# Sensitivity tiles handled at spread positions, and expert weights split from the third chunk on, in an eight-core graph and expert layer kernel

## The chip, the cores and the metric

The kernel runs on all 8 cores of one Trainium2 chip. Each core has a matrix engine (TensorE, PE in the rows, with its weight loads as PEld), a vector engine (VectorE, DVE), an activation engine (ScalarE, ACT), GpSimd (POOL) and a sync engine (SyncE, SP) that issues the DMAs; 16 DMA engines move data between HBM and the core. The cores exchange nothing. The metric is the device time in microseconds of the slowest core.

## The reference

N = 4096 nodes with D = 128 features and one matrix adj of 4096 x 4096. Four stages follow each other, each with a residual:

```
ax = adj @ layernorm(x)  and  adj @ x2          # stage 1, two branches
h  = ax + (1 + eps) * ax;  3 x: h = relu(h @ W[i].T + b[i])
x  = x + concat(h1, h2) @ Wm.T + bm
x  = x + selected-half FFN(layernorm(x)) + layernorm(x)      # stage 2, top-k
w  = where(adj < 1, exp(-(1/adj - 1)**2 / (2*0.5*0.5)), 0)   # sensitivity
x  = x + w @ (layernorm(x) @ W + B)                          # stage 3
x  = x + MoE(layernorm(x)), 8 experts, top 2                 # stage 4
```

Every core computes all 4096 rows of stage 1 (its own 512 first) and of stage 2, but only its own 512 rows of stages 3 and 4. So it needs all of adj for stage 1, and for stage 3 only the sensitivity of the tiles of its own 512 columns of the transposed matrix.

## The kernel before

Matrix products keep fp32 precision by splitting both operands into a high and a low part and running three matmuls.

**The first pass.** Stage 1 runs in 8 chunks (c = 0 to 7, `NC`) of 512 output nodes; each has 16 positions (p = 0 to 15, `NU1`). Position p is one unit n = 16c + p: a raw tile of adj of 128 x 1024 (512 KB) is loaded by SP into one of four buffers (`raw`), ScalarE writes its high part (`hi`), the DVE the low part (`lo`), and TensorE runs 12 matmuls (`main1`). A raw tile's load waits until the low part of the unit four before it is done (`lo_ready`), and a high part waits until TensorE has finished the unit four before it (`unit_done`). SP thus stands about four units ahead of the DVE, and the DVE up to four ahead of TensorE. All engines run strict queues in the order in which the code is written.

Between the units of chunk c each engine does other work at fixed positions:

- the three layers of chunk c-1: TensorE runs them at positions 2, 5 and 8 (`LAYER_AT`) and the merge at 11. ScalarE reads the chunk's sums at 2 and the layers' outputs at 6, 9 and 12 (`layer_out`), and the DVE writes low parts: `sums_low` at 3 and `layer_low` at 7 and 10. The second layer of TensorE's position 5 needs `layer_low` of position 7.
- the norm, residual and router of chunk c-1 on the DVE, whose `scale` GpSimd computes at the end of the chunk.
- the sensitivity of the 16 tiles of this core, in chunks 1 to 6, in groups g = c-1 of three (`SENS`, slots s = 0 to 2 with a 512 KB buffer each; the last group has one). SP loads the tile, the DVE masks it (`mask`), ScalarE takes the logarithm (`logarithm`) and its negated exponential (`reciprocal`), the DVE squares (`square`), ScalarE takes the exponential (`sensitivity`), and SP stores the tile to HBM for stage 3. A slot's load waits for the store of the group before.
- the split of the 16 expert weight blocks (8 of W1, 8 of W2, 256 KB each) into high and low parts: SP loads a block (`load_raw_weights`, into `stage`), GpSimd splits it (`split_weights`, into `phi` and `plo`), and SP stores both (`store_parts`). `PARTS` says which blocks a chunk has. They are needed in stage 4 only.

After the pass the stored tiles and parts are loaded again, behind a wait for the last unit.

Of the kernel before, what the change touches and what calls it, by code (L numbers as in the profile page):

```python
# [23 lines left out]
def build_program(nc, adj_tiles, x_in, x2_in, wpack_in, rows_in, moe_w1_in, moe_w2_in, sens_dram, parts_dram, out, cols, first_cols, rows):  # L24
# [14 lines left out]
    NC = N // CW  # L39
    CT = CW // P  # L40
    U1 = 2
    NU1 = T // U1
# [9 lines left out]
    SB = 3  # L52
    SENS = [list(range(s, min(s + SB, NU1))) for s in range(0, NU1, SB)]
    NS = len(SENS)
    PARTS = {1: (0, 1, 2), 2: (3, 4), 3: (5, 6), 4: (7, 8), 5: (9, 10), 6: (11, 12, 13), 7: (14, 15)}
    EG = 2
    PARTS_IN_AT, PARTS_OUT_AT = {7: 0, 8: 1, 11: 2}, {10: 0, 12: 1, 14: 2}
    COUNT_FROM, COUNT_STEP = 16, 4
    LATE = CT * (NC - 4)
    LAYER_AT = (2, 5, 8)  # L60
# [12 lines left out]
    with ctx:  # L73
# [215 lines left out]
        def _(sp):  # L289

            def load_x(i):
                a, b = XG[i]
                sp.dma_start(XU[:, a:b, :], x_v[:, a:b, :]).then_inc(x_in_s[i], 16)
# [5 lines left out]
            def load_sens(g, s):  # L299
                if s < len(SENS[g]):  # L300
                    if g:

                        sp.wait_ge(sens_stored[s], 16 * g)
                    sp.dma_start(sens[s][:, :], adj_tiles[SENS[g][s], :, :]).then_inc(sens_in[s], 16)

            def store_sens(g, s):
                if s < len(SENS[g]):
                    sp.wait_ge(sens_ready, SENS[g][s] + 1)
                    sp.dma_start(sens_dram[SENS[g][s], :, :], sens[s][:, :]).then_inc(sens_stored[s], 16)
# [8 lines left out]
            def store_parts(i):  # L318
# [2 lines left out]
                sp.dma_start(parts_dram[0, i // E, :, m], phi[i % 2][:, :].bitcast(f32)).then_inc(parts_stored[i % 2], 16)  # L321
                sp.dma_start(parts_dram[1, i // E, :, m], plo[i % 2][:, :].bitcast(f32)).then_inc(parts_stored[i % 2], 16)

            load_x(0)
            load_x2(0)
            for c in range(NC):
                for p in range(NU1):
                    n = c * NU1 + p
                    if n >= A1:

                        sp.wait_ge(lo_ready, n - (A1 - 1))
                    sp.dma_start(raw[n % A1][:, :], adj_tiles[n, :, :]).then_inc(adj_in[n % A1], 16)
# [12 lines left out]
                    if n == 7:
                        load_x2(4)
                    if n == 9:
                        sp.dma_start(rw[:, :], rows_in[0, :].partition_broadcast(P)).then_inc(rw_in, 16)
                    if n == 10:
                        sp.dma_start(wp1[:, :], wpack_in[:, 0:first_cols]).then_inc(wp_in, 16)  # L350
                        sp.dma_start(wp[:, :], wpack_in[:, first_cols:]).then_inc(wp_in, 16)
                    if p in (2, 3, 4) and 2 <= c <= NS + 1:
                        store_sens(c - 2, p - 2)
                    if p in (4, 5, 6) and 1 <= c <= NS:
                        load_sens(c - 1, p - 4)
                    if c and p in PARTS_IN_AT and PARTS_IN_AT[p] < len(PARTS[c]):
                        load_raw_weights(PARTS[c][PARTS_IN_AT[p]])
                    if c and p in PARTS_OUT_AT and PARTS_OUT_AT[p] < len(PARTS[c]):
                        store_parts(PARTS[c][PARTS_OUT_AT[p]])


            sp.wait_ge(unit_done, ALL1)
# [173 lines left out]
        def _(act):  # L536
# [94 lines left out]
                        act.wait_ge(m_ready, 6 * c - 6 + 2 * i + 2 - b)  # L631
                        act.activation(mhi[b], ms[:, b, :], ACT.Copy).then_inc(mhi_ready, 1)

            LOG_AT, RECIPROCAL_AT, LAYER_OUT_AT = {5: 0, 7: 1, 8: 2}, {10: 0, 11: 1, 13: 2}, {6: 0, 9: 1, 12: 2}

            def first_pass(c):
                for p in range(NU1):
                    hi(c, p)
                    if p == 0 and 2 <= c <= NS + 1:
                        sensitivity(c - 2, 2)  # L640
                    if p == 2:
                        sums_high(c)
                    if p in LAYER_OUT_AT:
                        layer_out(c, LAYER_OUT_AT[p])
                    if c <= NS:
                        if p in LOG_AT:
                            logarithm(c - 1, LOG_AT[p])
                        if p in RECIPROCAL_AT:
                            reciprocal(c - 1, RECIPROCAL_AT[p])
                        if p in (14, 15):  # L650
                            sensitivity(c - 1, p - 14)

            x2_high(0)
            hi(0, 0)
# [119 lines left out]
        def _(dve):  # L774
# [132 lines left out]
                    dve.wait_ge(mhi_ready, 6 * c - 6 + 2 * i + 2 - b)  # L907
                    dve.tensor_tensor(mlo[b], ms[:, b, :], mhi[b].bitcast(f32), ALU.subtract).then_inc(mlo_ready, 1)  # L908

            MASK_AT, SQUARE_AT, LAYER_LOW_AT = {4: 0, 5: 1, 6: 2}, {11: 0, 12: 1, 14: 2}, {7: 1, 10: 2}  # L910

            def first_pass(c):
                for p in range(NU1):
# [15 lines left out]
                        with_bias(c)  # L929
                    if p == 5 and c == NC - 1:  # L930
                        with_bias(NC)
                    if c <= NS:
                        if p in MASK_AT:
                            mask(c - 1, MASK_AT[p])
                        if p in SQUARE_AT:
                            square(c - 1, SQUARE_AT[p])
                    if p == (15 if c < NC - 1 else 13):
                        residual(c)
                        stats_of(c)
# [676 lines left out]
```

## Time and profile before

| what | value |
|---|---|
| time, median of 3 runs | 577.88 us (577.8 to 579.49) |
| time of the profiled execution | 580.41 us |
| its span on the slowest core (core 0) | 578.7 us |
| spans of the eight cores | 570.9 to 578.7 us |
| TensorE busy | 548.6 us (95%), 2461 matmuls |
| VectorE busy | 420.3 us (73%) |
| ScalarE busy | 349.9 us (60%) |
| GpSimd busy | 174.6 us (30%) |
| DMA, read and written | 102.03 MB and 17.04 MB, 206 GB/s over the span |

The span runs from the first to the last instruction of a core. The time is that of the whole execution and 1.7 us longer than the span. Matmuls are pipelined, so the start-to-start distance of two rows says more than a row's own length. On core 0 the first pass runs from about 10 to 425 us, and chunk 1 begins at about 67 us.

### The profile page before, as it was taken

The page shows a single profiled execution, that of the slowest core. Times are in us where ns is not written, and L with a number is a line of the kernel's source. Part 1 is how long each engine was busy: PE and PEld are TensorE (multiplying, and loading weights), DVE is VectorE, ACT ScalarE, POOL GpSimd, SP SyncE. Part 2 cuts the span into 40 slices and gives each one's busy share as a digit, 9 for nine tenths or more (in the row PEclk, how much of TensorE's full clock was granted, in tenths as well). Part 3 has the DMA queues.
Part 4 walks back from the last instruction along what each step waited for, and adds up shares of the span by engine and source line. Part 5 has one row for each costly group of instructions (what it writes and reads, how often), then busy time and mean ns, then how long its engine had stood idle before and what let it go on. Part 6 is the DMA issues. An engine that isn't in the chain of part 4 may idle for free.

```text
span 578.7 us, 7130 instructions; the slowest of 8 cores (570.9 to 578.7 us)
## 1 busy us (share of the span) xinstructions
PE 548.6 (95%) x2461; PEld 438.5 (76%) x2461; DVE 420.3 (73%) x793; ACT 349.9 (60%) x513; POOL 174.6 (30%) x171
## 2 busy tenths in 40 slices
PE   2788988999999999999999999999999999999997
PEld 2577876888888788888878888888866666887785
DVE  4374866768967977886896667675659878938896
ACT  4667566558657765865676565445326766637663
POOL 4777923004001200400220050040202331306784
PEclk9989997999999999999999999999999999999999
DMA  8966799888789859988986986676049701930000
GB/s 242 321 209 204 210 321 211 247 282 271 255 245 342 246 191 302 257 266 264 310 262 206 293 264 216 202 236 201 2 136 319 271 1 33 273 132 1 2 1 18
DMA packets 36868, 119.53 MB, mean 207 GB/s; under 512 B 3936, under 2 KB 4704, under 8 KB 36704
## 3 DMA queue, kind: packets, MB, share of 16 engines
q1 hardware_dynamic: 36832, 119.08, 65.9%
q8 instruction: 19, 0.31, 0.2%
q14 instruction: 17, 0.14, 0.1%
HBM read 102.03 MB, written 17.04 MB: 206 GB/s over the span
## 4 chain that ended last, share of the span: by engine, by line
PE 68%; DVE 15%; ACT 5%; POOL 4%; DMA 3%; issue 2%; SPq 0%; ACTq 0%; DVEq 0%; POOLq 0%
PE bank L1219 20%; PE bank L1221 19%; PE bank L1220 19%; DMA raw<-adj_tiles_dram 3%; PE bank L1264 3%; DVE alo L821 2%; PE bank L1297 2%; ACT ahi L560 2%; ACT hT L550 2%; PE bank L1396 2%; DVE XU L1097 1%; DVE mparts L908 1%; POOL rs_y L417 1%; POOL xlo L430 1%; PE bank L1254 1%
## 5 line engine op out<-in xcount | busy, mean ns | idle before, releaser
L821 DVE TENSOR_TENSOR alo<-raw,ahi 128x1024 fp32r<-128x1024 f32 x128 | 170.1, 1333 | 111.9 <-ACT ahi L560 111.4
L1219 PE MATMUL bank<-ahi,xhi 128*128 128x512 f32 x512 | 204.5, 399 | 18.0 <-DVE alo L821 17.3
L560 ACT ACTIVATE ahi<-raw 128x1024 fp32r<-128x1024 f32 x128 | 135.0, 1059 | 131.9 <-PE bank L1221 105.3
L1220 PE MATMUL bank<-alo,xhi 128*128 128x512 f32 x512 | 201.6, 394 | 0.0
L1221 PE MATMUL bank<-ahi,xlo 128*128 128x512 f32 x512 | 201.5, 394 | 0.0
L1219 PEld LDWEIGHTS bank<-ahi,xhi 128*128 128x128 f32 x512 | 97.7, 191 | 40.7 <-DVE alo L821 18.6
L1220 PEld LDWEIGHTS bank<-alo,xhi 128*128 128x128 f32 x512 | 97.7, 191 | 20.8 <-issue 0.7
L1221 PEld LDWEIGHTS bank<-ahi,xlo 128*128 128x128 f32 x512 | 97.3, 190 | 21.0
L484 POOL TENSOR_TENSOR phi<-stage,cp 128x512 fp32r<-128x512 f32 x16 | 22.5, 1403 | 134.7 <-DMA stage<-moe_w_dram 134.7
L460 POOL TENSOR_SCALAR rs_v<-mv 128x4 f32<-128x4 f32 x7 | 2.5, 357 | 145.0 <-DVE mv L860 145.0
L532 POOL TENSOR_TENSOR hlo<-hfull,hhi 128x512 fp32r<-128x512 f32 (+1 forms) x24 | 31.5, 1343 | 12.4 <-ACT hhi L733 12.3
L1396 PE MATMUL bank<-wt,VM 128*128 128x256 f32 x128 | 28.6, 380 | 1.1 <-ACT VM L693 1.1
L1297 PE MATMUL bank<-hT,wp 128*128 128x512 f32 x64 | 29.5, 599 | 0.0
L908 DVE TENSOR_TENSOR mparts<-ms,mparts 128x512 fp32r<-128x512 f32 x28 | 28.8, 1068 | 0.0
L629 ACT ACTIVATE ms<-bank,wp 128x512 f32<-128x512 f32 x42 | 27.6, 674 | 1.8 <-PE bank L1221 1.8
L1396 PEld LDWEIGHTS bank<-wt,VM 128*128 128x128 f32 x128 | 23.9, 190 | 5.2 <-issue 2.1
L486 POOL TENSOR_TENSOR plo<-stage,phi 128x512 fp32r<-128x512 f32 x16 | 26.1, 1632 | 1.3
L467 POOL TENSOR_TENSOR zp<-zT,zp 128x512 fp32r<-128x512 f32 x8 | 11.2, 1394 | 43.2 <-ACT zp L587 43.2
L596 ACT ACTIVATE hT<-bank,wp 128x512 f32<-128x512 f32 x32 | 19.9, 712 | 3.5 <-PE bank L1221 3.5
L1219 PE MATMUL bank<-mparts,gparts 128*128 128x512 f32 x42 | 17.5, 417 | 4.0 <-DVE mparts L908 3.8
L550 ACT ACTIVATE hT<-XU,nmr,rs_y 128x128 f32<-128x128 f32 x32 | 13.2, 484 | 12.0 <-POOL nmr L419 12.0
L838 DVE SCALAR_TENSOR_TENSOR sens<-sens 128x1024 f32<-128x1024 f32 x16 | 19.5, 1219 | 0.0
(231 smaller groups left out, 809.2 us busy)
## 6 DMA issues: line engine op xcount, KB each, us to landing
raw<-adj_tiles_dram SPq DMA_DIRECT2D x128, 512.0 KB, 6.1
sens<-adj_tiles_dram SPq DMA_DIRECT2D x16, 512.0 KB, 8.8
sens_dram<-sens SPq DMA_DIRECT2D x16, 512.0 KB, 6.7
wt<-sens_dram SPq DMA_DIRECT2D x8, 1024.0 KB, 11.5
stage<-moe_w_dram SPq DMA_DIRECT2D x16, 256.0 KB, 9.1
parts_dram<-phi SPq DMA_DIRECT2D x16, 256.0 KB, 5.1
parts_dram<-plo SPq DMA_DIRECT2D x16, 256.0 KB, 6.1
w1hi<-parts_dram SPq DMA_DIRECT2D x4, 512.0 KB, 21.3
```

What stands on the lines that cost most here:

```text
L486: pool.tensor_tensor(lo, src, hi.bitcast(f32), ALU.subtract).then_inc(wlo_ready, 1)
L532: pool.tensor_tensor(hlo[e % 2][:, k, h], hfull[e % 2][:, k, h], hhi[e % 2][:, k, h].bitcast(f32), ALU.subtract).then_inc(hlo_ready, 1)
L550: act.activation(hT[:, g % 4, k * D:(k + 1) * D], XU[:, t, :], ACT.Identity, bias=nmr[:, t:t + 1], scale=rs_y[:, t:t + 1]).then_inc(x1n_r, 1)
L560: act.activation(ahi[n % R1][:, :], raw[n % A1][:, :], ACT.Copy).then_inc(hi_ready, 1)
L629: act.activation(ms[:, b, :], bank[2 + b][:, :], ACT.Relu, bias=wp[:, a:a + 1]).then_inc(m_ready, 1)
L821: dve.tensor_tensor(alo[n % R1][:, :], raw[n % A1][:, :], ahi[n % R1][:, :].bitcast(f32), ALU.subtract).then_inc(lo_ready, 1)
L908: dve.tensor_tensor(mlo[b], ms[:, b, :], mhi[b].bitcast(f32), ALU.subtract).then_inc(mlo_ready, 1)
L1219: pe.matmul(dst, whi, mhi, start=start, stop=False)
L1220: pe.matmul(dst, whi, mlo, start=False, stop=False)
L1221: return pe.matmul(dst, wlo, mhi, start=False, stop=stop)
L1297: pe.matmul(down_bank(f)[:, :], wp1[:, a:a + D], hidden(f)[:, k, :], start=k == 0, stop=k == HB - 1).then_inc(down_done, 1)
L1396: last = pe.matmul(bank[(2, 0)[h]][:, HALF[h]], VM[:, i * CT + t, :], wt[i][:, t, HALF[h]], start=i == 0 and t == 0, stop=i == NC - 1 and ...
```

## The change

Three things move, all in tables of positions. No instruction's shape changes, and there are as many sensitivity operations and weight splits as before.

The positions of the sensitivity work were side by side, and are now counted as a unit number 16(g+1) + position, which may run into the next chunk. For slots 0, 1 and 2 of a group:

| step | engine | before | after |
|---|---|---|---|
| load | SP | 4, 5, 6 | 0, 5, 11 |
| mask | DVE | 4, 5, 6 | 1, 6, 12 |
| logarithm | ScalarE | 5, 7, 8 | 3, 8, 14 |
| reciprocal | ScalarE | 10, 11, 13 | 4, 10, 15 |
| square | DVE | 11, 12, 14 | 5, 11, 17 |
| exponential | ScalarE | 14, 15, 16 | 7, 13, 19 |
| store | SP | 18, 19, 20 | 13, 18, 24 |

The weight blocks leave chunk 1: chunks 1 to 7 had 3, 2, 2, 2, 2, 3, 2 blocks and have 0, 2, 2, 2, 3, 3, 4. SP loaded them at 7, 8, 11 and stored them at 10, 12, 14; now at 3, 7, 12 and 10, 15, 20, and in the last chunk at 2, 5, 8, 11 and 7, 10, 13, 15.

```diff
-    PARTS = {1: (0, 1, 2), 2: (3, 4), 3: (5, 6), 4: (7, 8), 5: (9, 10), 6: (11, 12, 13), 7: (14, 15)}
+    PARTS = {1: (), 2: (0, 1), 3: (2, 3), 4: (4, 5), 5: (6, 7, 8), 6: (9, 10, 11), 7: (12, 13, 14, 15)}
...
-    PARTS_IN_AT, PARTS_OUT_AT = {7: 0, 8: 1, 11: 2}, {10: 0, 12: 1, 14: 2}
+    PARTS_IN_AT = {c * NU1 + p: i for c in PARTS for i, p in zip(PARTS[c], (3, 7, 12) if c < NC - 1 else (2, 5, 8, 11))}
+    PARTS_OUT_AT = {c * NU1 + p: i for c in PARTS for i, p in zip(PARTS[c], (10, 15, 20) if c < NC - 1 else (7, 10, 13, 15))}
+    SENS_UNITS = [(g, s) for g in range(NS) for s in range(len(SENS[g]))]
+
+    def sens_at(positions):
+
+        return {NU1 * (g + 1) + positions[s]: (g, s) for g, s in SENS_UNITS}
...
+            LOAD_AT, STORE_AT = sens_at((0, 5, 11)), sens_at((13, 18, 24))
...
+            LOG_AT, RECIPROCAL_AT, WEIGHT_AT = sens_at((3, 8, 14)), sens_at((4, 10, 15)), sens_at((7, 13, 19))
...
+            MASK_AT, SQUARE_AT = sens_at((1, 6, 12)), sens_at((5, 11, 17))
...
+                    if c * NU1 + p in SQUARE_AT:
+                        square(*SQUARE_AT[c * NU1 + p])
+                    if c * NU1 + p in MASK_AT:
+                        mask(*MASK_AT[c * NU1 + p])
```

The code's line numbers after the change are six or seven higher (`layer_low` L908 is L914, the raw load L332 is L339).

SP's queue, from behind the load of the first layers' weights (chunk 0, position 11) on. Before:

```order
L332 DMA raw<-adj_tiles_dram 128x1024 [waits lo_ready] x10
L304 DMA sens<-adj_tiles_dram 128x1024
L332 DMA raw<-adj_tiles_dram 128x1024 [waits lo_ready]
L304 DMA sens<-adj_tiles_dram 128x1024
L332 DMA raw<-adj_tiles_dram 128x1024 [waits lo_ready]
L304 DMA sens<-adj_tiles_dram 128x1024
L332 DMA raw<-adj_tiles_dram 128x1024 [waits lo_ready]
L316 DMA stage<-moe_w_dram 128x512
L332 DMA raw<-adj_tiles_dram 128x1024 [waits lo_ready]
L316 DMA stage<-moe_w_dram 128x512
```

The same place of the changed kernel:

```order
L339 DMA raw<-adj_tiles_dram 128x1024 [waits lo_ready] x6
L310 DMA sens<-adj_tiles_dram 128x1024
L339 DMA raw<-adj_tiles_dram 128x1024 [waits lo_ready] x5
L310 DMA sens<-adj_tiles_dram 128x1024
L339 DMA raw<-adj_tiles_dram 128x1024 [waits lo_ready] x6
L310 DMA sens<-adj_tiles_dram 128x1024
L339 DMA raw<-adj_tiles_dram 128x1024 [waits lo_ready] x2
L315 DMA sens_dram<-sens 128x1024 [waits sens_ready]
```

The three sensitivity loads stood one raw tile apart with two weight stages behind them, and now have five and six raw tiles between them and no stage.

The DVE's queue in chunk 2, from the low part of position 1 on (VM is the norm, mparts behind bank sums_low, mparts behind ms layer_low). Before, the masks L838 stand at 4, 5 and 6:

```order
L864 TENSOR_SCALAR VM<-x,mv,rs_y 128x128 x4
L821 TENSOR_TENSOR alo<-raw,ahi 128x1024
L903 TENSOR_TENSOR mparts<-bank,mparts 128x512 x2
L821 TENSOR_TENSOR alo<-raw,ahi 128x1024
L838 SCALAR_TENSOR_TENSOR sens<-sens 128x1024
L821 TENSOR_TENSOR alo<-raw,ahi 128x1024
L838 SCALAR_TENSOR_TENSOR sens<-sens 128x1024
L821 TENSOR_TENSOR alo<-raw,ahi 128x1024
L838 SCALAR_TENSOR_TENSOR sens<-sens 128x1024
L821 TENSOR_TENSOR alo<-raw,ahi 128x1024
L908 TENSOR_TENSOR mparts<-ms,mparts 128x512 x2
```

After it, from the square L850 and mask L844 of position 1 on:

```order
L850 SCALAR_TENSOR_TENSOR sens<-sens 128x1024
L844 SCALAR_TENSOR_TENSOR sens<-sens 128x1024
L827 TENSOR_TENSOR alo<-raw,ahi 128x1024
L870 TENSOR_SCALAR VM<-x,mv,rs_y 128x128 x4
L827 TENSOR_TENSOR alo<-raw,ahi 128x1024
L909 TENSOR_TENSOR mparts<-bank,mparts 128x512 x2
L827 TENSOR_TENSOR alo<-raw,ahi 128x1024 x2
L850 SCALAR_TENSOR_TENSOR sens<-sens 128x1024
L827 TENSOR_TENSOR alo<-raw,ahi 128x1024
L844 SCALAR_TENSOR_TENSOR sens<-sens 128x1024
L827 TENSOR_TENSOR alo<-raw,ahi 128x1024
L914 TENSOR_TENSOR mparts<-ms,mparts 128x512 x2
```

A square and a mask now stand ahead of the norm and sums_low, and ahead of layer_low one square and one mask instead of three masks.

## Rows read from the trace of the kernel before

**Rows 1.** Cores: microseconds from first to last instruction, mean granted TensorE clock.

```profile
core 0: 578.7 us, clock 0.991
...
core 2: 577.5 us, clock 0.991
core 3: 570.9 us, clock 0.994
core 4: 576.2 us, clock 0.994
```

**Rows 2.** Windows of cores 0, 2, then 3 and 4 with both windows.

```profile
core 0: us, PE busy (x) PEld busy (x) DVE busy (x) ACT busy (x) POOL busy (x), PEclk, DMA share, GB/s
60.00:110.00 50.00, 46.17 (x191) 37.11 (x190) 35.26 (x29) 29.06 (x35) 21.50 (x21) 0.93 0.89 249
...
60.00:110.00 50.00, 47.71 (x206) 38.67 (x205) 38.81 (x31) 31.39 (x37) 23.85 (x22) 0.97 0.85 247
...
60.00:110.00 50.00, 50.00 (x229) 41.35 (x229) 40.33 (x41) 32.91 (x38) 25.53 (x23) 1.00 0.93 283
110.00:420.00 310.00, 309.79 (x1411) 255.68 (x1410) 230.72 (x309) 186.36 (x212) 49.59 (x40) 1.00 0.78 238
...
60.00:110.00 50.00, 48.74 (x222) 39.77 (x221) 39.47 (x32) 32.92 (x38) 25.78 (x22) 1.00 0.86 259
110.00:420.00 310.00, 308.73 (x1401) 254.67 (x1400) 231.46 (x313) 187.06 (x211) 51.04 (x41) 1.00 0.77 242
```

**Rows 3.** Timeline of core 0's TensorE, chunk 1, [idle before <-releaser].

```profile
88.89 0.79 PE L1219 MATMUL bank<-mparts,gparts 128*128 128x512 f32 x1 [3.80 <-DVE mparts L908]
```

**Rows 4.** Chain of core 0, 60 to 100 us: start, length, what.

```profile
68.17 12.41 DMA raw<-adj_tiles_dram
...
94.35 0.43 PE bank L1221
...
95.34 0.23 PE bank L1221
```

**Rows 5.** Raw loads (L332) issued from 40 to 62 us, core 0.

```profile
DMA to landing us min/median/max: 3.4/4.7/5.6
```

**Rows 6.** The page's DMA issues, core 0: count, KB each, median to landing.

```profile
raw<-adj_tiles_dram SPq DMA_DIRECT2D x128, 512.0 KB, 6.1
...
sens_dram<-sens SPq DMA_DIRECT2D x16, 512.0 KB, 6.7
...
stage<-moe_w_dram SPq DMA_DIRECT2D x16, 256.0 KB, 9.1
```

**Rows 7.** Timeline of core 0's SP queue: the first sensitivity load.

```profile
65.68 0.43 SPq L304 DMA_DIRECT2D sens<-adj_tiles_dram  x1
```

**Rows 8.** Timeline of core 0's DVE in chunk 1: layer_low twice.

```profile
87.31 3.20 DVE L908 TENSOR_TENSOR mparts<-ms,mparts 128x512 fp32r<-128x512 f32 x2
...
99.29 1.28 DVE L908 TENSOR_TENSOR mparts<-ms,mparts 128x512 fp32r<-128x512 f32 x2
```

**Rows 9.** Chain of core 4: raw loads on it in chunks 2 and 5.

```profile
119.62 10.13 DMA raw<-adj_tiles_dram
...
273.08 9.99 DMA raw<-adj_tiles_dram
```

**Rows 10.** Timeline of core 0's DVE in chunk 4: sums_low, mask, layer_low.

```profile
226.33 1.28 DVE L903 TENSOR_TENSOR mparts<-bank,mparts 128x512 fp32r<-128x512 f32 x2
...
228.66 1.22 DVE L838 SCALAR_TENSOR_TENSOR sens<-sens 128x1024 f32<-128x1024 f32 x1
...
238.12 3.25 DVE L908 TENSOR_TENSOR mparts<-ms,mparts 128x512 fp32r<-128x512 f32 x2
```

**Rows 11.** Timeline of core 0's TensorE in chunk 4: its first layer.

```profile
231.50 0.39 PE L1219 MATMUL bank<-mparts,gparts 128*128 128x512 f32 x1
```

**Rows 12.** Timeline of core 0's POOL in chunk 4.

```profile
237.59 1.50 POOL L484 TENSOR_TENSOR phi<-stage,cp 128x512 fp32r<-128x512 f32 x1 [21.02 <-DMA stage<-moe_w_dram]
239.18 1.64 POOL L486 TENSOR_TENSOR plo<-stage,phi 128x512 fp32r<-128x512 f32 x1
```

More of the change, by code:

```diff
@@ L351, in _ @@
                         sp.dma_start(wp[:, :], wpack_in[:, first_cols:]).then_inc(wp_in, 16)
[L352 to L359, printed above, removed]
+                    if n in STORE_AT:
+                        store_sens(*STORE_AT[n])
+                    if n in LOAD_AT:
+                        load_sens(*LOAD_AT[n])
+                    if n in PARTS_IN_AT:
+                        load_raw_weights(PARTS_IN_AT[n])
+                    if n in PARTS_OUT_AT:
+                        store_parts(PARTS_OUT_AT[n])
             sp.wait_ge(unit_done, ALL1)
@@ L632, in layer_out @@
                         act.activation(mhi[b], ms[:, b, :], ACT.Copy).then_inc(mhi_ready, 1)
-            LOG_AT, RECIPROCAL_AT, LAYER_OUT_AT = {5: 0, 7: 1, 8: 2}, {10: 0, 11: 1, 13: 2}, {6: 0, 9: 1, 12: 2}
+            LOG_AT, RECIPROCAL_AT, WEIGHT_AT = sens_at((3, 8, 14)), sens_at((4, 10, 15)), sens_at((7, 13, 19))
+            LAYER_OUT_AT = {6: 0, 9: 1, 12: 2}
             def first_pass(c):
                 for p in range(NU1):
+                    n = c * NU1 + p
                     hi(c, p)
-                    if p == 0 and 2 <= c <= NS + 1:
-                        sensitivity(c - 2, 2)
                     if p == 2:
@@ L644, in first_pass @@
                         layer_out(c, LAYER_OUT_AT[p])
[L645 to L651, printed above, removed]
+                    if n in LOG_AT:
+                        logarithm(*LOG_AT[n])
+                    if n in RECIPROCAL_AT:
+                        reciprocal(*RECIPROCAL_AT[n])
+                    if n in WEIGHT_AT:
+                        sensitivity(*WEIGHT_AT[n])
             x2_high(0)
@@ L908, in layer_low @@
                     dve.tensor_tensor(mlo[b], ms[:, b, :], mhi[b].bitcast(f32), ALU.subtract).then_inc(mlo_ready, 1)
[L910 removed]
+            MASK_AT, SQUARE_AT = sens_at((1, 6, 12)), sens_at((5, 11, 17))
+            LAYER_LOW_AT = {7: 1, 10: 2}
             def first_pass(c):
@@ L931, in first_pass @@
                         with_bias(NC)
[L932 to L936, printed above, removed]
+                    if c * NU1 + p in SQUARE_AT:
+                        square(*SQUARE_AT[c * NU1 + p])
+                    if c * NU1 + p in MASK_AT:
+                        mask(*MASK_AT[c * NU1 + p])
                     if p == (15 if c < NC - 1 else 13):
```

## The prediction

> **What bounds the kernel now.** The cores come first [rows 1]: core 0 ends at 578.7 us and core 3 at 570.9, the others between, although all do the same work, so the question is where a slow core loses what a fast one does not. The windows answer it [rows 2]. From 110 to 420 us TensorE is busy 309.79 of 310 us on core 3 and 308.73 on core 4: nearly six chunks of neighbour sums with nothing to gain but that last microsecond. The cores part between 60 and 110 us, the first chunk that carries sensitivity and weight work (chunk 1). There core 3 runs 229 matmuls at clock 1.00, core 4 222, core 2 206 at 0.97 and core 0 191 at 0.93. What comes before 60 us (start, norms, x parts) and after 420 us is the same code in both kernels.
>
> TensorE's own rows show core 0's loss [rows 3]: at 88.89 us a layer matmul starts after 3.80 us of idleness, released by the DVE's low part of the first layer's output (layer_low, L908), which the queue holds behind unit 23's low part. Behind the gap the clock is at its lower level of 1.2 GHz: the chain of core 0 shows matmuls 0.43 us apart up to 94.35 us and 0.23 after it [rows 4]. The time between 88.89 and 94.8 us is thus run at half pace, which costs some 3.1 us more. Together 6.9 us. By counts: 38 matmuls short of core 3, at 50/229 = 0.218 us each, 8.3 us; records and window edges make that the rougher figure, and I take 6.9 for core 0.
>
> What released the gap stands in the same chain [rows 4]: the load of a raw tile, issued at 68.17 us, took 12.41 us to land. In the quiet stretch before 62 us the same load takes 3.4 to 5.6 us [rows 5], and 6.1 us is its median over the run [rows 6]. SP's queue says why: from 65.68 us on [rows 7] three 512 KB sensitivity loads follow, one raw tile apart, and then two weight stages. The transfers share what the core's DMA gives (its DMA engines are 0.89 busy over these 50 us [rows 2]), so all of them land late, the raw tile that everything waits for among them. The second ingredient is a slow layer_low: 3.20 us for its two halves at 87.31 us against 1.28 at 99.29 [rows 8], while GpSimd was splitting a weight block.
>
> **The change, part by part.** *Chunk 1 loses its weight work.* PARTS gives chunk 1 nothing: three stage loads (0.75 MB), three splits and six stores (1.5 MB) leave it. *The sensitivity loads spread*: SP issues them at positions 0, 5 and 11 instead of 4, 5 and 6. The first goes out behind raw tile 16, four units (12 matmuls at 0.23 us, some 2.7 us each) earlier than now, when the queue is nearly quiet. Between 62 and 85 us there remain seven raw tiles and one or two sensitivity loads instead of three, with two stages. The stall vanishes as soon as that raw load lands in less than 12.41 - 3.80 = 8.6 us. The bounds are 5.6 us (the longest of the quiet stretch) and 12.4 (no better); the traffic is nearer the quiet stretch plus one neighbour, so I take 6 to 7 us: gone, with 1.5 to 2.5 us to spare. With no GpSimd instruction beside layer_low there are another 1.9 us (3.20 - 1.28). With the gap goes the clock dip, since its rows follow the gap directly.
>
> *What each core then needs.* Core 0: 578.7 - 6.9 = 571.8. Core 2, by counts, (229 - 206) x 0.218 = 5.0: 577.5 - 5.0 = 572.5. Core 4, 7 x 0.218 = 1.5: 576.2 - 1.5 = 574.7. Core 3 keeps 570.9. The kernel's time is that of the slowest, so core 4 now sets it, and the gain is 578.7 - 574.7 = 4.0 us at this point, not core 0's 6.9.
>
> *Chunks 2 to 6.* Core 4 also loses about 1.1 us between 110 and 420 us (309.79 - 308.73) [rows 2]. Its chain names the same pair: raw loads of 10.13 us at 119.62 and 9.99 us at 273.08, each at the place of the sensitivity burst [rows 9]. After the change loads and stores stand five or more units apart, and the weight stages at 3, 7 (and 12) have at most one sensitivity load just ahead. So I take 0.5 to 1.1 us back: span 573.6 to 574.2.
>
> *Masks, squares, logarithms, exponentials.* Same 16 of each, same sizes: no busy time changes. The order changes on two strict queues. At position 1 the DVE now has a square and a mask (2 x 1.22 us [rows 10]) ahead of the norm and sums_low. In chunk 4 sums_low began at 226.33 us and ended 1.3 later; TensorE's first layer matmul began at 231.50 [rows 10, 11]. That leaves 3.9 us for two instructions of 2.4, most of which fall into the DVE's idle time between units: 0 us. If that idle time were not there, 2.4 of 3.9 would be used, still 0. ScalarE gives up one operation at 14, 15 and 0 and takes one at 7, 13 and 3; it is busy 186 of 310 us [rows 2]. 0 us.
>
> *SP's waits.* A store at 13, 18 or 24 waits for the exponential at 7, 13 or 19, and SP runs four units ahead of the DVE: that exponential is done when SP arrives. Today's stores follow theirs within a unit. A sensitivity load waits for its slot's store, three units (8.2 us) earlier, against 6.7 us to land [rows 6]: 1.5 us to spare, and a raw tile queued behind it has further slack. The weight parts are stored seven or eight units after their load in chunks 2 to 6, and 9.1 us to land plus 3.1 to split (1.50 + 1.64 [rows 12]) are 12.2 us, under five units (13.6). In the last chunk they come five units after it, once four (10.9 us), but that one store stands behind the last raw tile, so nothing waits behind it. 0 us, perhaps a small gain, since TensorE waits for nothing here today.
>
> *The last chunk* takes four weight blocks instead of two. The last stage is issued at position 11, lands some three units later in DVE terms, is split in 3 us and precedes the scale of position 13 by about a unit. If it were late, the norm behind it would be late by as much: at most one split, 3 us; I take 0.
>
> **Sum.** On the profiled execution: span 578.7 - 4.0 - (0.5 to 1.1) = 573.6 to 574.2, and with the 1.7 us around it (580.41 - 578.7) the time is 575.3 to 575.9. The unprofiled median was 577.88, 2.5 us lower, which I read as core 0's bad luck in the profiled execution: with core 4 slowest it would be 576.2 + 1.7 = 577.9. The gain is then 2.6 us (576.2 down to 573.6) and the time 577.88 - 2.6 = 575.3; by taking the whole 4.5 off the median it would be 573.4. I take **574.8 us**, nearer the first, as a core's late start at 60 us stays.
>
> **The weight splits against the DVE.** The row: layer_low takes 3.25 us at 238.12, with GpSimd's split beginning at 237.59 [rows 10, 12]. The block loaded at position 7 keeps its place afterwards, but lands sooner: its median is 9.1 us today against 6.1 for a raw tile of twice the size [rows 6]. Up to 3 us of its 3.1 us split are then over when layer_low begins, and the second split beside it (position 8) is gone elsewhere. The Trainium skill, page SBUF — State Buffer, section Who interferes with whom, says that a DVE instruction with two SBUF inputs contends with a GpSimd instruction that reads SBUF, and that the one that comes second is blocked for the whole instruction. By that rule three splits moved out of chunk 1 block the DVE just as long in a later chunk; the trace agrees on the blocking (3.25 against 1.28 us). Were TensorE to wait for each of the three, 3 x 1.9 us would come back, 574.8 + 5.7 = 580.5 us; by the rows it waits for the DVE only at layer_low, and the sum stays.
>
> **Rivals.** *No change (0.13)*: the raw loads are slow because of what all eight cores draw at once, not because of this core's burst. For it: core 3 and core 0 carry the same burst, and only core 0 stalls long; 12.41 us could be chance. Against it: core 4's two long loads at the same place in other chunks. A core would stay at core 4's 576.2 us, and with 1.7 around it the kernel at 577 to 578 us.
> *A larger gain (0.06)*: the late starts of cores 2 and 4 at 60 us shrink as well, because those cores were luckless too; all cores as core 3, 570.9 + 1.7 = 572.6, or below 572.
> *Slower (0.07)*: a split lands on layer_low in each of chunks 2 to 7, later than today. Today's 3.25 us version delays TensorE little (0.21 us of idleness on core 3 in all these chunks), but leaves no slack that a row shows: from the point at which layer_low ends 1 us later than now, every chunk pays. Six chunks of 1 us: 574.8 + 6 = 580.8; a gap as long as core 0's would add 3 us of lower clock each time. For it: the load at position 7 keeps its place in chunks 2 to 6, and the last chunk has one at 8. Against it: a less loaded queue only moves it forward.
> *The forecast (0.74)*: 573 to 576.1 us.
>
> A measurement of this kernel can tell about 0.3% (1.7 us) from no change. Faster by more: forecast and larger gain, 0.80; within: 0.13; slower: 0.07. The range leaves out the slower case and the far end of the larger gain: 572.3 to 577.4.
>
> **What would show it.** Chunk 1 (60 to 110 us) with 225 or more matmuls on every core and clock 1.00; no idle gap of TensorE over 1 us after 60 us and before 420; raw loads at 62 to 85 us landing in under 8.6 us; layer_low at chunk 1 at 1.28 us; core spans within 4 us of each other instead of 7.8. The forecast is wrong if raw loads still take 10 us there, if TensorE waits for L914 (the new number of layer_low) by a microsecond in chunks 2 to 7, or if a core's loss turns out to lie before 60 us.

## The result and the profile after

| | before | changed |
|---|---|---|
| time, median | 579.09 us (577.01 to 581.01) | 576.56 us (573.69 to 577.46) |
| ratio, with 95% interval | | 0.9958 (0.9945 to 0.9971) |
| time of the profiled execution | 580.41 us | 577.37 us |
| span of core 0, the slowest | 578.7 us | 575.7 us |

The changed kernel is faster by 0.42%, 2.4 us. The prediction was 3.1 us (577.88 to 574.8), and its range and its side hold. The time itself is 1.8 us above the forecast and 0.5 us outside the 573 to 576.1 us of its main case; the kernel before, too, measured 1.2 us more than the 577.88 that the prediction started from. Behind the sum stands a wait that it did not have. In the experiments, as here, times are medians of the runs in the chip's usual state, without those in which some cores showed a lower granted clock and the time was over 1.5% longer.

The cores first, as in [rows 1]: microseconds from first to last instruction and the mean granted clock of TensorE.

```profile
core 0: 575.7 us, clock 0.990
...
core 2: 573.1 us, clock 0.994
core 3: 571.7 us, clock 0.997
core 4: 572.4 us, clock 0.994
...
core 6: 573.1 us, clock 0.994
```

The spread is 4.0 us instead of 7.8. Core 0 lost 3.0 us and core 4 3.8, but core 3, the undisturbed one, gained 0.8. The windows that answer to [rows 2], of cores 0, 3, 4 and 6, have the same columns: length, then busy time and instructions of PE, PEld, DVE, ACT and POOL, the clock, the DMA share and GB/s.

```profile
core 0: us, PE busy (x) PEld busy (x) DVE busy (x) ACT busy (x) POOL busy (x), PEclk, DMA share, GB/s
60.00:110.00 50.00, 48.13 (x211) 39.45 (x210) 34.09 (x29) 31.79 (x38) 18.14 (x16) 0.97 0.77 240
110.00:420.00 310.00, 310.00 (x1414) 256.98 (x1413) 236.55 (x317) 187.48 (x213) 59.58 (x47) 1.00 0.80 246
...
60.00:110.00 50.00, 48.28 (x220) 39.81 (x220) 35.59 (x38) 31.20 (x36) 16.29 (x17) 1.00 0.77 243
...
60.00:110.00 50.00, 48.27 (x221) 39.83 (x220) 36.10 (x39) 31.40 (x36) 16.51 (x15) 1.00 0.80 242
110.00:420.00 310.00, 310.00 (x1416) 256.76 (x1415) 237.66 (x310) 187.05 (x213) 67.22 (x47) 1.00 0.83 243
...
60.00:110.00 50.00, 50.00 (x228) 41.53 (x227) 35.63 (x34) 32.83 (x37) 15.87 (x16) 0.99 0.81 243
```

From 110 to 420 us TensorE is now busy all 310.00 us, on every core. From 60 to 110 us only core 6 is busy throughout; core 3, which had been busy 50.00 us with 229 matmuls, has 1.7 us of idleness. What it waits for stands in core 0's waits (engine, line, releaser: us, times, longest us) and in its timeline:

```profile
PE bank L1225 <- POOL gparts L462: 1.9, 1, 1.9
```

```profile
78.35 0.50 PE L1225 MATMUL bank<-mparts,gparts 128*128 128x512 f32 x1 [1.87 <-POOL gparts L462]
```

The late piece is not the DVE's layer_low of [rows 3] but `gparts`, the high and low parts of the layers' weights, which GpSimd writes once, ahead of chunk 1's first layer. Seven cores have this wait, of 1.7 to 1.9 us. On the eighth, core 6, chunk 1 begins at 69.5 us instead of 66.2 to 68.2, while GpSimd begins the splits at about the same time as elsewhere, and it is done in time. The chain of core 0 (start, length, what) shows GpSimd's whole queue on the path, and behind it matmuls first at 0.23 us, then at half pace:

```profile
60.92 1.99 POOL upw L450
62.98 2.16 POOL upw L452
65.13 1.40 POOL wp L454
66.54 6.16 POOL gparts L458 x6
72.77 5.54 POOL gparts L462 x6
78.35 0.50 PE bank L1225
...
79.54 0.23 PE bank L1226
79.77 0.39 PE bank L1227
80.16 0.43 PE bank L1225
```

The steps ahead of `gparts` are the parts of another weight (`upw`) and one subtraction (`wp`), which TensorE needs only after the first pass. The raw loads issued from 60 to 90 us on core 0, which answer to the 12.41 us of [rows 4], and the page's DMA issues, which answer to [rows 6]:

```profile
DMA to landing us min/median/max: 4.4/5.4/6.5
```

```profile
raw<-adj_tiles_dram SPq DMA_DIRECT2D x128, 512.0 KB, 5.9
...
sens_dram<-sens SPq DMA_DIRECT2D x16, 512.0 KB, 7.0
stage<-moe_w_dram SPq DMA_DIRECT2D x16, 256.0 KB, 6.3
```

And layer_low in chunk 1, which answers to [rows 8]:

```profile
86.67 1.29 DVE L914 TENSOR_TENSOR mparts<-ms,mparts 128x512 fp32r<-128x512 f32 x2
```

So the late raw load and the slow layer_low are both gone, as forecast, and TensorE waits elsewhere.

### The profile page after: what moved, and what is told of

It reads as the page before. It is cut to its first block, busy times and chain, and to the rows that moved or that the text cites. A ratio compares the mean times of both kernels' runs of the same rounds, so it can differ in the third digit from the quotient of the medians.

```text
span 575.7 us, 7130 instructions; the slowest of 8 cores (571.7 to 575.7 us)
## 1 busy us (share of the span) xinstructions
PE 546.9 (95%) x2461; PEld 438.0 (76%) x2461; DVE 419.8 (73%) x793; ACT 349.2 (61%) x513; POOL 178.1 (31%) x171
## 4 chain that ended last, share of the span: by engine, by line
PE 74%; DVE 12%; POOL 6%; ACT 3%; DMA 2%; issue 2%; SPq 1%; DVEq 0%; ACTq 0%; POOLq 0%
PE bank L1225 22%; PE bank L1227 21%; PE bank L1226 21%; PE bank L1270 3%; PE bank L1303 2%; DMA raw<-adj_tiles_dram 2%; PE bank L1402 2%; DVE XU L1103 1%; ACT hT L557 1%; POOL gparts L458 1%; ACT ahi L567 1%; DVE rs_y L794 1%; POOL gparts L462 1%; PE bank L1260 1%; DVE hfull L1148 1%
## 5 line engine op out<-in xcount | busy, mean ns | idle before, releaser
L827 DVE TENSOR_TENSOR alo<-raw,ahi 128x1024 fp32r<-128x1024 f32 x128 | 167.6, 1316 | 106.6 <-ACT ahi L567 105.7
L491 POOL TENSOR_TENSOR phi<-stage,cp 128x512 fp32r<-128x512 f32 x16 | 20.7, 1291 | 116.3 <-DMA stage<-moe_w_dram 116.3
L493 POOL TENSOR_TENSOR plo<-stage,phi 128x512 fp32r<-128x512 f32 x16 | 27.9, 1743 | 1.3
L844 DVE SCALAR_TENSOR_TENSOR sens<-sens 128x1024 f32<-128x1024 f32 x16 | 25.1, 1570 | 0.0
L850 DVE SCALAR_TENSOR_TENSOR sens<-sens 128x1024 f32<-128x1024 f32 x16 | 25.1, 1567 | 0.0
L914 DVE TENSOR_TENSOR mparts<-ms,mparts 128x512 fp32r<-128x512 f32 x28 | 22.1, 829 | 0.0
```

Of the source, the lines that this page charges most:

```text
L493: pool.tensor_tensor(lo, src, hi.bitcast(f32), ALU.subtract).then_inc(wlo_ready, 1)
L827: dve.tensor_tensor(alo[n % R1][:, :], raw[n % A1][:, :], ahi[n % R1][:, :].bitcast(f32), ALU.subtract).then_inc(lo_ready, 1)
L844: dve.scalar_tensor_tensor(out=sens[s][:, :], in0=sens[s][:, :], scalar=1.0, in1=sens[s][:, :], op0=ALU.is_lt, op1=ALU.mult).then_inc(msk_ ...
L850: dve.scalar_tensor_tensor(out=sens[s][:, :], in0=sens[s][:, :], scalar=2.0, in1=sens[s][:, :], op0=ALU.subtract, op1=ALU.mult).then_inc(q ...
```

## Where the time of each kernel lies

Every experiment below is read by the same three stretches of each core's profile, which add up to its span: from the start to the first matmul of unit 16, from there to the end of chunk 1, and from there to the end. They are worked out from the start times of TensorE's rows. The second boundary lies eight matmuls, 1.8 us, ahead of the first matmul of unit 32 in every kernel, so the column of chunk 1 is the chunk without its last 1.8 us, and the next column has them. The first stretch is 65.6 to 69.5 us in all of these kernels and has nothing of the change in it. Waits are TensorE's from 60 to 425 us, with the longest one, and the loads are raw loads issued from 60 to 90 us, medians and longest over the eight cores.

```
kernel                    chunk 1       behind it       wait for gparts    wait for layer_low   raw loads
before                    47.8 to 54.8  456.5 to 458.3  core 5: 0.8        6 cores, up to 3.8   6.2 to 8.0, 12.5
changed                   47.7 to 51.5  455.8 to 456.0  7 cores, 1.7-1.9   none                 4.7 to 5.7, 8.6
sens_only                 49.0 to 52.4  455.8 to 456.2  7 cores, 1.7-2.9   core 6: 0.7          5.8 to 6.3, 9.6
parts_only                47.7 to 50.8  455.8 to 457.6  none               2 cores, up to 2.8   5.4 to 6.4, 13.5
late_mask                 47.7 to 48.9  455.7 to 456.3  2 cores, 0.8       none                 5.0 to 5.8, 9.2
layers_first              47.7          455.7 to 456.2  none               none                 4.8 to 5.5, 7.7
before_layers_first       47.7 to 49.5  455.7 to 457.8  none               6 cores, up to 0.7   6.3 to 8.2, 10.8
sens_only_layers_first    48.1 to 48.6  455.8 to 456.2  none               6 cores, up to 0.6   5.5 to 6.6, 11.3
parts_only_layers_first   47.7          455.7 to 457.8  none               4 cores, up to 1.4   5.1 to 6.3, 10.4
```

47.7 us is this stretch of chunk 1 without any loss (the whole chunk then takes 49.6). Before, its median over the eight cores was 50.2 us, now it is 49.8. Behind it the median fell from 457.1 to 455.9 us. Each line is one profiled execution, and that is not always a typical one: that of the kernel before took 580.41 us against a median of 579.09, that of parts_only was the slowest of its six runs and that of before_layers_first the fastest of its ten.

## The experiments

The theory after the result had three parts: the spread of the sensitivity loads brings the raw tiles on time; because they are on time, and because a mask now stands at position 1, the DVE is busier while GpSimd splits `gparts`, and lengthens it; the weight blocks' move is worth little beside the spread. The rival was that it is the weight blocks' leaving chunk 1 that removes its stall, and that the new wait comes from somewhere else. The first four kernels ran beside one set of runs of the kernel before (578.74 us), the last four beside another (579.25 us).

### sens_only: the sensitivity positions alone

PARTS and its positions stay as before; loads, masks, logarithms and so on take the new positions.

```diff
+            LOAD_AT, STORE_AT = sens_at((0, 5, 11)), sens_at((13, 18, 24))
+            LOG_AT, RECIPROCAL_AT, WEIGHT_AT = sens_at((3, 8, 14)), sens_at((4, 10, 15)), sens_at((7, 13, 19))
+            MASK_AT, SQUARE_AT = sens_at((1, 6, 12)), sens_at((5, 11, 17))
```

> The kernel before with the sensitivity positions of the change alone; weight blocks stay in chunks 1 to 7 as 3, 2, 2, 2, 2, 3, 2 at positions 7, 8, 11. Theory (the burst of three sensitivity loads made the raw tiles late): the raw loads between 60 and 90 us land in under 8.6 us, no layer_low wait of over 1 us remains in chunk 1, the new wait for GpSimd's layer weights (about 1.9 us at the first layer of chunk 1) is there as in the changed kernel, and layer_low in chunks 2 to 5 still takes 2.4 to 3.2 us, since both splits of a chunk stand beside it; ratio to before 0.996 to 0.998. Rival (the weight stages in chunk 1 were the cause): raw loads of 10 us or more in chunk 1 and a layer_low wait of 2 us or more; ratio 0.999 to 1.003.

Measured: 576.65 us, ratio 0.9962 (0.9942 to 0.9982), as expected. The wait for `gparts` is there on seven cores, up to 2.9 us, and the longest wait for layer_low is 0.7 us. Raw loads reach 9.6 us, above the 8.6 that the theory gave as the limit. In chunks 2 and later layer_low keeps its slow form, as the DVE's timeline of core 3 shows, and yet TensorE of the same core is never idle:

```profile
133.41 3.23 DVE L914 TENSOR_TENSOR mparts<-ms,mparts 128x512 fp32r<-128x512 f32 x2
...
182.97 3.23 DVE L914 TENSOR_TENSOR mparts<-ms,mparts 128x512 fp32r<-128x512 f32 x2
...
232.53 3.23 DVE L914 TENSOR_TENSOR mparts<-ms,mparts 128x512 fp32r<-128x512 f32 x2
```

```profile
110.00:420.00 310.00, 310.00 (x1414) 256.70 (x1413) 233.68 (x314) 186.64 (x212) 54.84 (x41) 1.00 0.77 237
```

A split beside layer_low costs nothing there once the raw tiles come on time. The microsecond behind chunk 1 comes back on all cores by the spread alone (455.8 to 456.2 us).

### parts_only: the weight blocks alone

```diff
+    PARTS = {1: (), 2: (0, 1), 3: (2, 3), 4: (4, 5), 5: (6, 7, 8), 6: (9, 10, 11), 7: (12, 13, 14, 15)}
+    PARTS_IN_AT = {c * NU1 + p: i for c in PARTS for i, p in zip(PARTS[c], (3, 7, 12) if c < NC - 1 else (2, 5, 8, 11))}
+    PARTS_OUT_AT = {c * NU1 + p: i for c in PARTS for i, p in zip(PARTS[c], (10, 15, 20) if c < NC - 1 else (7, 10, 13, 15))}
```

> The kernel before with the weight blocks of the change alone; the sensitivity work stays side by side. Theory (the burst of sensitivity loads is the cause, the weight splits a second one): raw loads in chunk 1 still take 9 to 12 us, TensorE still waits 1 to 2 us there, but layer_low of chunk 1 takes 1.3 us, not 3.2; in chunks 2 to 5 layer_low is near 1.3 to 2.4 us; ratio 0.997 to 1.000. Rival (the weight stages were the cause): no wait in chunk 1, ratio 0.994 to 0.996, and nothing left for the sensitivity positions.

Measured: 575.25 us, ratio 0.9947 (0.9924 to 0.9971). The theory's expectation missed, and the ratio is the one that the rival gave. The move of the weight blocks alone gains 0.53%, no less than the whole change (0.42%) or the spread alone (0.38%), whose intervals overlap with its own: it removes most of the stall and does not bring the new wait, since no mask stands at position 1. With the burst of three sensitivity loads still in place, seven cores lose nothing in chunk 1, although their longest raw loads there take 10.1 to 11.6 us. One core, core 1, loses 3.1 us of chunk 1, and sets the profiled span, 576.4 us. Its waits, its raw loads from 60 to 90 us and its window:

```profile
PE bank L1220 <- DVE mparts L909: 3.9, 2, 2.8
```

```profile
DMA to landing us min/median/max: 3.4/6.4/13.5
```

```profile
60.00:110.00 50.00, 47.19 (x215) 38.92 (x214) 35.25 (x31) 32.36 (x38) 14.21 (x16) 1.00 0.68 212
```

So the burst alone can still stall a core, by a load of 13.5 us, but here it did so on one core of eight: the stall of the kernel before needed the burst and the weight work together. What the weight work adds stands in core 0's rows of the kernel before, the DVE's on its chain first and then GpSimd's at the same time:

```profile
85.14 2.25 DVE alo L821
87.39 1.46 DVE mparts L908
```

```profile
85.04 1.27 POOL L486 TENSOR_TENSOR plo<-stage,phi 128x512 fp32r<-128x512 f32 x1
86.26 2.03 POOL L484 TENSOR_TENSOR phi<-stage,cp 128x512 fp32r<-128x512 f32 x1
```

Beside these splits the low part of unit 23 took 2.25 us instead of 1.23, and the first half of layer_low, which released TensorE, 1.46 instead of the 0.61 us of core 1's chain in parts_only. That is 1.9 of the 3.80 us of the gap. The burst's other cost stays: up to 1.2 us on cores 1 and 3 between 110 and 420 us, where they wait for layer_low (L909).

### layers_first: the changed kernel with GpSimd's order turned

GpSimd splits the layers' weights first and then `upw` and `gnnW`: the lines stand behind the loops over `gparts` instead of ahead of them, and TensorE's wait for `upw` behind the first pass instead of ahead of it.

```diff
-            pool.tensor_tensor(upw[0][:, :], wp1[:, a:a + HB * P], zero, ALU.add).then_inc(upw_ready, 1)
-            pool.wait_ge(upw_ready, 1)
-            pool.tensor_tensor(upw[1][:, :], wp1[:, a:a + HB * P], upw[0][:, :].bitcast(f32), ALU.subtract).then_inc(upw_ready, 1)
-            pool.tensor_tensor(W("gnnW"), W("gnnW"), W("gnnWs"), ALU.subtract).then_inc(gnnw_ready, 1)
...
+            pool.tensor_tensor(upw[0][:, :], wp1[:, a:a + HB * P], zero, ALU.add).then_inc(upw_ready, 1)
+            pool.wait_ge(upw_ready, 1)
+            pool.tensor_tensor(upw[1][:, :], wp1[:, a:a + HB * P], upw[0][:, :].bitcast(f32), ALU.subtract).then_inc(upw_ready, 1)
+            pool.tensor_tensor(W("gnnW"), W("gnnW"), W("gnnWs"), ALU.subtract).then_inc(gnnw_ready, 1)
...
-            pe.wait_ge(upw_ready, 2)
...
+            pe.wait_ge(upw_ready, 2)
```

> The changed kernel, but GpSimd splits the twelve layer weight pieces (gparts) ahead of the feed-forward weights (upw) and gnnW, 5.6 us of work, and TensorE waits for upw only after the pass. Theory (the changed kernel's first layer waits for GpSimd because its queue holds that work first): the wait of 1.7 to 1.9 us on seven cores is gone, every core without a clock dip runs 228 to 230 matmuls from 60 to 110 us, spans fall by 2 us, ratio to before 0.991 to 0.993. Rival (the layer would then wait for the DVE's sums_low, which ends at about the same time): a wait of 1 us or more for L903-type work remains; ratio 0.994 to 0.996.

Measured: 574.56 us, ratio 0.9931 (0.9907 to 0.9954), and in the second set of runs 573.57 us, 0.9907 (0.9889 to 0.9926). The first interval still overlaps with that of the changed kernel (0.9945 to 0.9971), the second does not. GpSimd's timeline on core 0 has `gparts` done at 69.01 us instead of 78.30, which is 3.3 us behind the start of chunk 1 instead of 10.1:

```profile
58.40 5.13 POOL L453 TENSOR_TENSOR gparts<-wp,cp 128x128 fp32r<-128x128 f32 x6
63.61 5.40 POOL L457 TENSOR_TENSOR gparts<-wp,gparts 128x128 fp32r<-128x128 f32 x6
68.97 2.02 POOL L459 TENSOR_TENSOR upw<-wp,cp 128x512 fp32r<-128x512 f32 x1
```

Its window from 60 to 110 us on the same core:

```profile
60.00:110.00 50.00, 50.00 (x229) 41.61 (x228) 35.26 (x39) 31.64 (x36) 14.88 (x16) 1.00 0.80 255
```

TensorE is busy throughout. The stretch of chunk 1 takes 47.7 us on every core. The wait was worth 2 us of it on seven cores.

### late_mask: the changed kernel with one tile's mask later

Only the first tile of chunk 1 moves: mask from position 1 to 4, logarithm from 3 to 5, reciprocal from 4 to 6, square from 5 to 8, exponential from 7 to 9. A fourth position in each table stands for it. GpSimd's order stays.

```diff
-            MASK_AT, SQUARE_AT = sens_at((1, 6, 12)), sens_at((5, 11, 17))
+            MASK_AT, SQUARE_AT = sens_at((1, 6, 12, 4)), sens_at((5, 11, 17, 8))
```

> The changed kernel with one tile moved: the first tile of the first group is masked at position 4 of chunk 1 instead of 1 (logarithm 5, reciprocal 6, square 8, exponential 9); all else stays. Theory (a DVE instruction with two inputs in on-chip memory lengthens GpSimd's instructions, so the mask at position 1 costs the layer weights about 2 us): the two groups of layer weight splits end 1.5 to 2.5 us sooner after the low part of unit 17, TensorE's wait for them shrinks from 1.8 to under 0.5 us; ratio to before 0.992 to 0.994. Rival (the raw tiles that now arrive in time keep the DVE busy enough by themselves): the wait stays at 1.3 us or more; ratio 0.995 to 0.997.

Measured: 574.35 us, ratio 0.9929 (0.9901 to 0.9956). The same twelve splits on core 0:

```profile
64.92 4.16 POOL L458 TENSOR_TENSOR gparts<-wp,cp 128x128 fp32r<-128x128 f32 x6
69.15 4.46 POOL L462 TENSOR_TENSOR gparts<-wp,gparts 128x128 fp32r<-128x128 f32 x6
```

8.6 us instead of the 11.7 of the changed kernel, by taking one mask and one square from the DVE's queue beside them. Cores 5 and 6 keep a wait of 0.8 us, where under 0.5 was expected; on the other six it is gone. That is the sharpest test of the mechanism, since GpSimd's own instructions are untouched.

### before_layers_first: the kernel before with GpSimd's order turned

The edit of layers_first, made on the kernel before; its first line stands for all:

```diff
-            pool.tensor_tensor(upw[0][:, :], wp1[:, a:a + HB * P], zero, ALU.add).then_inc(upw_ready, 1)
...
+            pool.tensor_tensor(upw[0][:, :], wp1[:, a:a + HB * P], zero, ALU.add).then_inc(upw_ready, 1)
```

> The kernel before with GpSimd's layer weight splits ahead of upw and gnnW, nothing else. Theory (in the kernel before, TensorE waits for them on one core only, 0.8 us, since late raw tiles leave the DVE idle): the stalls of chunk 1 behind late raw tiles remain, ratio to before 0.998 to 1.002. Rival (the order of GpSimd's queue is worth 2 us by itself, as in the changed kernel): 0.995 to 0.997.

Measured: 577.34 us, ratio 0.9969 (0.9952 to 0.9986). The expectation of no change (0.998 to 1.002) missed, and the ratio lies in the rival's range. The sensitivity burst and the weight work are in place, the raw loads still take up to 10.8 us, but no core stalls in chunk 1 for more than 0.7 us at a time, and chunk 1 takes at most 49.5 us. The DVE's low parts ahead of the chunk differ. These are core 0's, in the kernel before and then here:

```profile
59.23 8.80 DVE L821 TENSOR_TENSOR alo<-raw,ahi 128x1024 fp32r<-128x1024 f32 x5 [0.41 <-ACT ahi L560]
```

```profile
58.67 5.87 DVE L821 TENSOR_TENSOR alo<-raw,ahi 128x1024 fp32r<-128x1024 f32 x4 [0.40 <-ACT ahi L560]
```

One takes 1.76 us on average where most have GpSimd's long `upw` instructions beside them, and 1.47 beside the short splits of `gparts`. On all eight cores the low part of unit 17 ends 0.5 to 0.6 us ahead of chunk 1 before and 1.8 to 2.2 us ahead of it here, and SP issues the raw load of unit 21, which waits for it, as much earlier. So the raw tiles of the burst are asked for some 1.5 us sooner. That this alone makes the waits smaller is argued; one profiled execution, the fastest of ten, does not show how often a stall comes back.

### sens_only_layers_first

The same edit, made on sens_only:

```diff
-            pool.tensor_tensor(upw[0][:, :], wp1[:, a:a + HB * P], zero, ALU.add).then_inc(upw_ready, 1)
...
+            pool.tensor_tensor(upw[0][:, :], wp1[:, a:a + HB * P], zero, ALU.add).then_inc(upw_ready, 1)
```

> Spread sensitivity positions, layer weight splits first, but the weight blocks where the kernel before has them. Theory (once raw tiles come in time, a slow layer_low of 3.2 us costs TensorE nothing, so the move of the weight blocks is worth nothing beside the spread): no wait over 0.8 us from 60 to 420 us, ratio 0.992 to 0.995, within 0.1% of layers_first (0.9931). Rival (the weight blocks in chunk 1 still cost there): a layer_low wait of 1 us or more in chunk 1 on several cores, ratio 0.995 to 0.997.

Measured: 573.95 us, ratio 0.9907 (0.9892 to 0.9922), below the 0.992 to 0.995 expected and the same as layers_first in the same set of runs. Weight blocks in chunk 1 lengthen its stretch from 47.7 us to between 48.1 and 48.6 in the profile, which the timing does not tell apart. Beside the spread, and with GpSimd's order turned, the move of the weight blocks is worth nothing that can be measured; without the spread it is worth much (parts_only).

### parts_only_layers_first

The same edit, made on parts_only:

```diff
-            pool.tensor_tensor(upw[0][:, :], wp1[:, a:a + HB * P], zero, ALU.add).then_inc(upw_ready, 1)
...
+            pool.tensor_tensor(upw[0][:, :], wp1[:, a:a + HB * P], zero, ALU.add).then_inc(upw_ready, 1)
```

> Weight blocks as in the change, layer weight splits first, but the sensitivity work side by side. Theory (the spread is worth what the burst still costs: one core in eight stalled 2.8 us in chunk 1, two lost 1.1 to 1.2 us later): ratio 0.994 to 0.996, a wait for layer_low on one or two cores, raw loads of 10 us or more in chunk 1. Rival (the move of the weight blocks is enough): no wait over 0.5 us on any core, ratio 0.992 to 0.994.

Measured: 574.78 us, ratio 0.9922 (0.99 to 0.9944). The theory's 0.994 to 0.996 missed: the ratio is the rival's, whose other sign, no wait over 0.5 us, did not come. Chunk 1 takes 47.7 us on all cores. What the burst still costs lies behind it: 457.6 and 457.8 us on cores 0 and 3, with waits for layer_low of up to 1.4 us, against at most 456.3 wherever the loads are spread. In the timing this is not told apart from layers_first_2, since the intervals overlap (0.9889 to 0.9926 there).

### layers_first_2: the second measurement of layers_first

The kernel of layers_first again, with no line changed, beside the last three; its edit is the diff shown there.

> The same kernel as layers_first, on the chip of the three others, to set the corner of the comparison: ratio 0.991 to 0.995 by the theory (all waits after 60 us gone, 2 us below the changed kernel); the rival, that the first measurement flattered it, gives 0.995 to 0.997.

Measured: 573.57 us, as given above. Its two ratios, 0.9931 and 0.9907, show how far two measurements of one kernel lie apart here, so which of the kernels between 0.9907 and 0.9931 is the fastest stays open.

## Why the prediction was right, and where it was not

**The stall of chunk 1: removed, and a new one in its place.** The prediction costed "Masks, squares, logarithms, exponentials" at 0 us after looking at two queues, the DVE's and ScalarE's. The queue that mattered was a third, GpSimd's, which shares its time with the DVE. The profile before had the rows. GpSimd's splits of `gparts` on core 0 ended at 73.35 us there:

```profile
65.57 5.13 POOL L451 TENSOR_TENSOR gparts<-wp,cp 128x128 fp32r<-128x128 f32 x6
70.78 2.57 POOL L455 TENSOR_TENSOR gparts<-wp,gparts 128x128 fp32r<-128x128 f32 x6
```

That was 2.0 us before TensorE wanted them (8.2 us into the chunk). Part of it was that the DVE stood idle beside the last of them, for 2.31 us, waiting for a high part:

```profile
73.95 1.23 DVE L821 TENSOR_TENSOR alo<-raw,ahi 128x1024 fp32r<-128x1024 f32 x1 [2.31 <-ACT ahi L560]
```

The changed kernel took that idleness away and put a mask and a square beside the splits, and they ended at 78.30 us, 1.9 us after TensorE wanted them. late_mask tells the two apart on core 0: the twelve splits take 7.7 us before, 8.6 us with the raw tiles on time and 11.7 with the mask and the square as well, so the larger part, 3.1 of 4.0 us, is the moved mask and square. The other cores agree. A split takes either its short or its long time, and of the twelve 3 to 6 are long before, 3 to 6 with the late mask, and 7 in the changed kernel (5 on core 6, which does not wait). The margin could have been seen: on core 5, with 6 long ones, TensorE already waited 0.8 us for `gparts`. The chunk's median of 50.2 us fell to 49.8 and not to 47.7.

**Its own tests of chunk 1.** Raw loads under 8.6 us: held on core 0 (longest 6.5), reached on core 6 (8.6). layer_low at 1.28 us: held (1.29). Clock 1.00: not on core 0 (0.97) and core 6 (0.99). 225 or more matmuls on every core: missed, 211 to 221 on all cores but core 6. No gap over 1 us: missed on seven cores. Core spans within 4 us of each other: held (4.0).

**What caused the stall before.** The prediction named the burst of sensitivity loads as what made the raw load late. Spread, the loads are shorter and the stall is gone: sens_only shows it. But the stall needed more than the burst, since parts_only keeps it and only one core of eight stalls. The limit of 8.6 us for the raw load (12.41 - 3.80) put the whole gap down to the load; in parts_only loads of 10.1 to 11.6 us cost seven cores nothing. The weight work, which the prediction counted beside the gap as 1.9 us of slow layer_low, was the other half of the gap itself. In the profile of before_layers_first, where only GpSimd's order is turned, both kinds of work stay and no wait exceeds 0.7 us, with the raw loads asked for earlier.

**The cores.** Core 0: forecast 571.8, measured 575.7. The 3.9 us are 3.6 of chunk 1 (51.5 us against 54.8 - 6.9 = 47.9), 1.0 of a later start (68.2 against 67.2 us), less 0.7 behind it. Core 4, which was to set the time at 573.6 to 574.2 us, came to 572.4: its chunk 1 kept 49.7 us where 1.5 were to go, but it started 1.6 us earlier and gained 2.3 us behind the chunk. Core 3, which was to keep 570.9, came to 571.7: 2.0 us longer in chunk 1 for the new wait, 0.8 gained behind it, and 0.2 earlier at the start, which gives the 0.8 within rounding. Which core is last is settled by luck more than the prediction allowed, in the start and in the clock.

**Chunks 2 to 6: right, a little small.** 0.5 to 1.1 us was forecast for core 4 and its idleness of 1.27 us went to nothing; the median of all cores behind chunk 1 fell by 1.2 us.

**SP's waits, the last chunk: right.** In SP's waits of core 0 before, and then after, the store of a weight part waited for its split, and loads for the store of their slot. The first is gone and the second is smaller:

```profile
SPq L321 <- POOL plo L486: 27.9, 8, 6.4
SPq L304 <- DMA sens_dram<-sens: 6.6, 6, 1.8
```

```profile
SPq L310 <- DMA sens_dram<-sens: 1.2, 2, 0.9
```

No later stretch became longer for the weight blocks moved into it, and the slower rival (splits on layer_low in every chunk) did not come: in sens_only layer_low takes 3.23 us in three chunks at no idleness.

**The sum.** 2.4 us of gain instead of 3.1 is the difference of two things. A pass as the prediction described it, with chunk 1 at 47.7 us on all cores, is that of layers_first, which gains 4.2 and 5.7 us (578.74 and 579.25 less 574.56 and 573.57), more than the forecast's 3.1. The new wait takes 2 us back, and more where the clock falls behind it. The number came out near for a reason that it did not have: it had taken core 4's late start as lasting, and had not counted the wait. It had also read the kernel without core 0's stall as core 4's 576.2 us, although core 2 ended at 577.5 us [rows 1] and core 6 at 576.6; its loss for core 0, 6.9 us, was near the 7.1 by which the chunk was longer than 47.7, though 88.89 to 94.8 us at half pace makes 3.0 and not 3.1.

## What to carry to other kernels

Before an instruction is moved on one engine, ask what runs beside it on the engine that shares time with it, and what slack that one's result has: here one mask and one square cost nothing on their own engine and 3.1 us of GpSimd's time (11.7 against 8.6). When late data comes on time, an engine that stood idle for it works again and slows what ran beside it (0.9 us of the splits on core 0), so list what had run beside the idle time and by how much each was early. And order one-time preparation by when it is first needed: moving three GpSimd instructions, whose results are needed after the first pass, behind the twelve needed in chunk 1 was worth about as much as the whole change (0.31% on the kernel before, 0.27 to 0.51% on the changed one, against 0.42%).

## What the runs showed of the hardware

GpSimd's small splits come in two lengths, with the DVE's work beside them. These are the twelve splits of core 0, first in the changed kernel and then with the late mask (min/median/max in ns):

```profile
L458 POOL TENSOR_TENSOR gparts<-wp,cp x6: 395/1378/1448, 66.5 to 71.2; 128x128 fp32r<-128x128 f32 x6
...
L462 POOL TENSOR_TENSOR gparts<-wp,gparts x6: 459/949/1467, 72.8 to 76.9; 128x128 fp32r<-128x128 f32 x6
```

```profile
L458 POOL TENSOR_TENSOR gparts<-wp,cp x6: 393/397/1385, 64.9 to 68.7; 128x128 fp32r<-128x128 f32 x6
...
L462 POOL TENSOR_TENSOR gparts<-wp,gparts x6: 452/457/1443, 69.2 to 72.2; 128x128 fp32r<-128x128 f32 x6
```

The short ones take 0.40 and 0.46 us and the long ones 1.38 and 1.45, one microsecond more, where the DVE's low parts beside them take 1.23 us. The Trainium skill, page SBUF — State Buffer, section Who interferes with whom, says that a DVE instruction with two inputs in SBUF contends with a GpSimd instruction that reads SBUF, and that the one that comes second is blocked until the other is done. By that rule a split of 0.4 us that comes second takes at most some 1.6 us (1.23 + 0.40, an estimate from these rows), and the trace agrees: the longest took 1.47. It cuts both ways: here it was GpSimd that lost, in [rows 8] it was layer_low.

The same wait did not cost each core the same. After 1.87 us of idleness core 0 ran at a lower granted clock, and core 3 after 1.7 us did not. Their windows from 80 to 90 us, core 0 first:

```profile
80.00:90.00 10.00, 10.00 (x39) 8.14 (x38) 4.26 (x5) 6.20 (x9) 0.00 (x0) 0.84 0.43 129
```

```profile
80.00:90.00 10.00, 10.00 (x45) 8.26 (x44) 4.88 (x5) 7.68 (x9) 0.00 (x0) 1.00 0.52 191
```

Core 0 took 51.5 us for chunk 1 and the other six with that wait 49.7 to 49.9, so the lower clock cost 1.7 us. Cores with waits of 1.8 us kept theirs, and why core 0 did not stays open. On parts_only a gap of 2.8 us, on core 1, left the clock at 1.00 as well. In sens_only core 2 and core 7 both waited 2.9 us, and from 60 to 110 us core 2 shows 0.97 and core 7 1.00.
